# One shared-expert chunk ahead of the routed tiles, seven behind, and gathered rows summed tile by tile

**Trace summary.** One profiled execution on the slowest core, in us unless ns is written; L12 is line 12 of the kernel. 1 busy time (PEld: TensorE's weight loads), 2 busy tenths in 40 slices (PEclk: granted clock), 3 DMA queues, 4 the chain that ended last, 5 costly groups with the idle time before them and its releaser, 6 DMA issues.

```text
span 2081.1 us, 34546 instructions
## 1 busy us (share of the span) xinstructions
PE 1754.2 (84%) x11590; PEld 646.3 (31%) x11590; DVE 916.4 (44%) x3060; ACT 1485.5 (71%) x1735; POOL 568.1 (27%) x683
## 2 busy tenths in 40 slices
PE   4898988889888888888999997788889789987870
PEld 1222222122212221121343443222323356665630
DVE  4244343223301101010477786456666556456546
ACT  3998999999999999999544445788879234433320
POOL 2231222212100000000013232442752536265065
PEclk9999999999999999999999997999999989998995
DMA  4544454444311010100003122331341223343212
GB/s 108 170 133 137 133 182 133 140 173 133 128 28 31 25 32 24 32 24 16 1 19 108 41 81 72 123 114 47 117 162 47 61 81 114 102 120 102 71 51 58
DMA packets 145236, 180.69 MB, mean 87 GB/s; under 512 B 18971, under 2 KB 118683, under 8 KB 139163
## 3 DMA queue, kind: packets, MB, share of 16 engines
q1 hardware_dynamic: 130771, 116.93, 19.4%
q0 software_dynamic: 14240, 60.84, 8.2%
HBM read 79.27 MB, written 98.44 MB: 85 GB/s over the span
## 4 chain that ended last, share of the span: by engine, by line
PE 44%; ACT 25%; issue 13%; DVE 12%; POOL 4%; DMA 1%; DVEq 0%; SPq 0%; POOLq 0%; ACTq 0%
ACT PR L830 23%; PE PS L1024 11%; PE PS L1089 6%; PE PS L1066 5%; PE PS L1004 5%; PE PS L1038 4%; PE PS L1106 3%; PE PS L944 2%; PE PS L1154 2%; PE PS L1096 2%; POOL PR L785 1%; POOL WT L785 1%; DVE YN L1697 1%; DVE PR L1672 1%; DVE YN L1274 1%
## 5 line engine op out<-in xcount | busy, mean ns | idle before, releaser
L830 ACT ACTIVATE PR<-PS 128x1536 f32<-128x1536 f32 (+1 forms) x972 | 1195.5, 1408 | 82.4 <-PE PS L1004 81.4
L1024 PE MATMUL PS<-PR,VG 128*32 128x512 f32 (+3 forms) x5632 | 717.1, 588 | 31.2 <-POOL PR L765 17.0
L1004 PE MATMUL PS<-QG,KG 32*128 32x512 bf16 (+4 forms) x2816 | 376.3, 377 | 124.6 <-ACT PR L830 104.6
L1004 PEld LDWEIGHTS PS<-QG,KG 32*128 32x128 bf16 (+1 forms) x2816 | 95.2, 92 | 668.4 <-ACT PR L830 548.8
L1321 DVE COPY OSB<-PS 128x512 f32<-128x512 f32 x32 | 22.1, 691 | 440.5 <-PE PS L1024 440.4
L1024 PEld LDWEIGHTS PS<-PR,VG 128*32 128x32 f32 x5632 | 118.2, 109 | 218.1 <-issue 185.0
L721 POOL MEMSET VG<- 128x1024 f32 x37 | 35.1, 950 | 516.8 <-PE PS L1024 516.8
L1066 PE MATMUL PS<-PR,MW 128*128 128x512 f32 x304 | 159.0, 607 | 16.9 <-DVE PR L1672 15.5
L897 ACT ACTIVATE PR<-PS,b 128x512 f32<-128x512 f32 x128 | 87.4, 686 | 114.8 <-PE PS L1038 114.7
L746 POOL TENSOR_TENSOR SQ<-QKF 128x512 bf16<-128x512 f32 (+1 forms) x22 | 29.7, 1351 | 446.8 <-issue 217.2
L1089 PE MATMUL PS<-MW,KG 128*128 x316 | 138.3, 520 | 12.9 <-DVE KG L1657 3.7
(11 more groups left out here) (213 smaller groups left out, 1856.1 us busy)
## 6 DMA issues: line engine op xcount, KB each, us to landing
expert_rows<-WT POOLq DMA_DIRECT2D x42, 1024.0 KB, 5.6
KG<-k_rows SPq DMA_DIRECT2D x64, 256.0 KB, 3.2
KG<-k_rows SPq DMA_DIRECT2D x32, 512.0 KB, 3.9
KG<-expert_rows SPq DMA_DIRECT2D x158, 64.0 KB
expert_rows<-KG SPq DMA_DIRECT2D x158, 64.0 KB
QG<-q_rows SPq DMA_DIRECT2D x64, 128.0 KB, 3.4
QG<-q_rows SPq DMA_DIRECT2D x32, 256.0 KB, 4.9
q_rows<-PT SPq DMA_DIRECT2D x16, 192.0 KB, 2.8
```

Source lines behind the costliest of these rows:

```text
L830: act.activation(PR[:, at:at + n, :], PS[:, bank:bank + n, :], ACT.Exp, scale=LAYERS[a].scale).then_inc(exped, 1)
L1004: last = pe.matmul(PS[:, slot(e) + n, col:col + CHUNK - off], KG[k][r0:r0 + rows, h // L.hps, kt * P:(kt + 1) * P], QG[k][r0:r0 + rows, h ...
L1024: last = pe.matmul(PS[32 * h:32 * h + 32, ACC, off:CHUNK], VG[:, v, kt, h, :], PR[:, (TB.at[u] + h) % RINGS[a], col:col + CHUNK - off], st ...
```

**Starting point.**

| What | Value |
|---|---|
| Time, median of 3 runs | 2076.36 us (2072.25 to 2076.36) |
| Profiled execution: its own time, its span | 2082.88 us, 2081.1 us |
| Busy share of the span: PE, DVE, ACT, POOL | 84%, 44%, 71%, 27% |
| Causal attention's last exponentials (L830) | end before 1620 us |
| Index of batch 1 written (L1413) | in 1570 to 1580 us |
| Index of batch 2, of batch 3 written | in 1690 to 1700, in 1740 to 1750 us |
| First share's gathers (L785) | in 1820 to 1920 us |
| Busy in 1840 to 1860 us: PE's expert product (L1089), DVE's L1697 | 7.42 us (x16), 5.63 us (x16) |
| Busy in 1800 to 1820 us: PE's expert product (L1089), DVE's L1697 | 10.28 us (x25), 0 |
| DVE's waits for gathered rows at L1697 after 1985 us | 8.0 us in 3 waits, longest 3.7 us |

**Computes.**

```python
# last layer, H = 128, I = 176, E = 16, K = 4, NS = 2
smask = ...                                   # the best 2 of 4 groups of experts
_, topk_idx = jax.lax.top_k(jnp.where(smask, sfc, 0.0), K)
topk_w = jnp.take_along_axis(scores, topk_idx, axis=1)
topk_w = topk_w / (topk_w.sum(-1, keepdims=True) + 1e-20)
act = silu(g) * u                             # per routed expert
y = jnp.einsum('tei,ehi,te->th', act, down_proj, combine_w)
y = y + silu(x @ shared_gate_w.T) * (x @ shared_up_w.T) @ shared_down_w.T
```

**Modification.** The shared expert's chunk 0 stays ahead of the expert tiles and chunks 1 to 7 come behind them. For chunks 1 to 6 (`SHARED_LAST`) the gathered rows are weighed straight into the buffer YSH, the first with a plain multiplication, and the shared output is added to it afterwards (Y1). For chunks 0 and 7 the shared output is copied into YSH first. The weighing is a step of its own (Z), one for each token tile of four operations, where it was the first part of Y2 with sixteen. Batch 1's scatters no longer wait for attention's last tick, the logits of chunk 6 wait for the first expert tile's last step, the routing steps of batch 2 come first in the queue, and `order()` lets background steps in three times per iteration of the loop over chunks 1 to 7, with 3, 4 and 4 units between, instead of once with 11.

```diff
--- before.py
+++ after.py
@@ -58,7 +58,8 @@
 ZERO_ROWS = 16 * P
 SHARE_ROWS = tuple(-(-(E1 * cap + n * P) // ZERO_ROWS) * ZERO_ROWS for cap, n in zip(CAPS, SHARE_TILES))
 ZEROS = sum(SHARE_ROWS) // ZERO_ROWS
-SHARED = ((0, 4), (4, CHUNKS))
+SHARED = ((0, 1), (1, CHUNKS))
+SHARED_LAST = range(1, CHUNKS - 1)
 XGS, YTS = 6, 4
 LOOK = 2
 ROUTES = ((E0, 2, 1e-8), (E1, CHOSEN, 1e-20))
@@ -195,10 +196,8 @@
 
     kind = step[0]
     dve = {"N": 7, "P1": 4, "P2": 4, "P3": 4, "P4": 4, "F": 5, "D": 6, "E": 4, "W": 4, "Q": 5, "R": 5, "Y2": 5, "Y3": 5,
-           "L": 2, "G": 5, "B": 4, "T": 4, "Y1": 4, "I": 8, "J": 5, "K": 3, "H": 16}
-    pool = {"S": 11 if step[1] < 2 else 22, "VG": 7, "U": 5, "A": 5}
-    if kind == "Y2" and step[1] == 1 and step[3] == 0:
-        return 16, 0
+           "L": 2, "G": 5, "B": 4, "T": 4, "Y1": 4, "I": 8, "J": 5, "K": 3, "H": 16, "Z": 4}
+    pool = {"S": 11 if step[1] < 2 else 22, "VG": 7, "U": 4, "A": 5}
     if kind in ("N", "P1", "P2", "P3") and step[1] == 2 or kind == "G" and step[3] == 1:
         return 0, 0
     if kind == "S" and lead_in(*step[1:3]):
@@ -272,7 +271,7 @@
     for m in range(2):
         for c in range(CHUNKS):
             src = ("W", 1, c) if m == 0 else ("P1", 3, c)
-            add(("L", m, c), (src, 8), *([(("G", m, c // 2 - 1, 1 + ROUTE_PARTS[m]), 0)] if c >= 2 else []))
+            add(("L", m, c), (src, 8), *([(("T4", 0), 0)] if (m, c) == (1, CHUNKS - 2) else []), *([(("G", m, c // 2 - 1, 1 + ROUTE_PARTS[m]), 0)] if c >= 2 else []))
             if c % 2:
                 b = c // 2
                 add(("G", m, b, 0), (("L", m, c - 1), 6), (("L", m, c), 6))
@@ -294,8 +293,7 @@
                 for n in range(KT):
                     for k in range(CHOSEN):
                         former = ("U", 1, b, n, k - 1) if k else ("U", 1, b, n - 1, CHOSEN - 1)
-                        add(("U", 1, b, n, k), (("I", 1, b, PARTS["I"] - 1), 6), *([(former, 0)] if n or k else []),
-                            *([(("tick", 1, PHASES[1][1] - 1), 4)] if (b, n, k) == (1, 0, 0) else []))
+                        add(("U", 1, b, n, k), (("I", 1, b, PARTS["I"] - 1), 6), *([(former, 0)] if n or k else []))
                 if b == SHARES[SHARE_OF[b]][-1]:
                     add(("H", 1, b), (("J", 1, b), 2))
                     add(("K", 1, b), (("H", 1, b), 24))
@@ -304,18 +302,23 @@
             if m == 0:
                 add(("Y1", m, c), (("Y0", m, c), 6), *([(("Y2", m, c - 1, 5), 0)] if c else []))
                 add(("Y2", m, c, 0), (("Y1", m, c), 8))
-            else:
-                add(("Y1", m, c), (("Y0", m, c), 6))
-                for q in range(CT):
-                    for k in range(CHOSEN):
-                        former = ("A", 1, c, q, k - 1) if k else ("A", 1, c, q - 1, CHOSEN - 1) if q else ("A", 1, c - 1, CT - 1, CHOSEN - 1)
-                        add(("A", 1, c, q, k), (("T4", SHARE_AT[SHARE_OF[c // 2] + 1] - 1), 12), *([(former, 0)] if c or q or k else []),
-                            *([(("Y2", 1, c - 2, 0), 0)] if c >= 2 else []))
-                add(("Y2", m, c, 0), (("Y1", m, c), 8), (("A", 1, c, CT - 1, CHOSEN - 1), 30), *([(("Y2", m, c - 1, 5), 0)] if c else []))
-            parts("Y2", m, c)
-            if m == 0:
+                parts("Y2", m, c)
                 add(("Y3", m, c, 0), (("Y2", m, c, 5), 4))
                 parts("Y3", m, c)
+            else:
+                add(("Y1", m, c), (("Y0", m, c), 6), *([(("Z", 1, c, CT - 1), 0)] if c in SHARED_LAST else []))
+    for c in range(CHUNKS):
+        for q in range(CT):
+            for k in range(CHOSEN):
+                former = ("A", 1, c, q, k - 1) if k else ("A", 1, c, q - 1, CHOSEN - 1) if q else ("A", 1, c - 1, CT - 1, CHOSEN - 1)
+                add(("A", 1, c, q, k), (("T4", SHARE_AT[SHARE_OF[c // 2] + 1] - 1), 12), *([(former, 0)] if c or q or k else []),
+                    *([(("Z", 1, c - 2, CT - 1), 0)] if c >= 2 else []))
+            add(("Z", 1, c, q), (("A", 1, c, q, CHOSEN - 1), 14), *([] if c in SHARED_LAST else [(("Y1", 1, c), 2)]),
+                *([(("Z", 1, c, q - 1) if q else ("Z", 1, c - 1, CT - 1), 0)] if c or q else []))
+    for c in range(CHUNKS):
+        add(("Y2", 1, c, 0), (("Y1", 1, c), 4), (("Z", 1, c, CT - 1), 2), *([(("Y2", 1, c - 1, 5), 0)] if c else []))
+        parts("Y2", 1, c)
+    queue.sort(key=lambda entry: entry[0][0] not in ("G", "I", "J") or entry[0][1:3] != (1, SHARES[1][0]))
 
     steps, at, now, bank, free = [], {}, 0, [0], [0, 0]
 
@@ -385,8 +388,9 @@
                         until([(("Y0", m, i // NT[m] - 2), 0)])
                     emit(("down", m, i))
                 free[0] = max(free[0], now) + 3
-                background()
-                now += 7 if m == 0 else 11
+                for length in (7,) if m == 0 else (11,) if n == 0 else (3, 4, 4):
+                    background()
+                    now += length
             if m and n == 0:
                 until([(("Y0", 1, c1 - 1), 0)])
                 for i in range(-3 - XGS, SHARE_AT[-1]):
@@ -1681,30 +1685,40 @@
                     if m == 0:
                         ins = v.scalar_tensor_tensor(yn, PS[:, BG, :], 0.3, yn, ALU.mult, ALU.add)
                     else:
-                        ins = v.tensor_copy(YSH[:, tiles(c), :], PS[:, BG, :].rearrange("p (t m) -> p t m", t=CT))
+                        src = PS[:, BG, :].rearrange("p (t m) -> p t m", t=CT)
+                        if c in SHARED_LAST:
+                            ins = v.tensor_tensor(YSH[:, tiles(c), :], YSH[:, tiles(c), :], src, ALU.add)
+                        else:
+                            ins = v.tensor_copy(YSH[:, tiles(c), :], src)
                     ins.then_inc(emptied, 1)
                 if kind == "Y2":
                     _, m, c, k = step
                     if k == 0:
                         v.wait_ge(emptied, BANK["Y1", m, c])
-                    if k == 0 and m == 1:
-                        if c:
-                            v.wait_ge(finished[1], c)
-                        for q in range(CT):
-                            t = c * CT + q
-                            v.wait_ge(gathered[c % 2][q], 16 * CHOSEN * (c // 2 + 1))
-                            for n in range(CHOSEN):
-                                step_done(v.scalar_tensor_tensor(YN[:, q, :], GA[c % 2][:, q, n, :], WK[:, t, n:n + 1],
-                                                                 YN[:, q, :] if n else YSH[:, t, :], ALU.mult, ALU.add))
-                        v.nop().then_inc(combined, 1)
+                    y = YN[:, :, :] if m == 0 else YSH[:, tiles(c), :]
                     if k < 4:
-                        go_on(step[0:3], statistics(1, c, lambda q: YN[:, q, :]), k == 3)
+                        go_on(step[0:3], statistics(1, c, lambda q: y[:, q, :]), k == 3)
                     if k == 4:
-                        step_done(normalise(1, c, YN[:, :, :], YN[:, :, :]))
+                        step_done(normalise(1, c, y, y))
                     if k == 5:
-                        v.tensor_tensor(X[:, tiles(c), :], X[:, tiles(c), :], YN[:, :, :], ALU.add).then_inc(finished[m], 1)
+                        v.tensor_tensor(X[:, tiles(c), :], X[:, tiles(c), :], y, ALU.add).then_inc(finished[m], 1)
                         if m == 0:
                             v.wait_ge(finished[0], c + 1)
+                if kind == "Z":
+                    _, _, c, q = step
+                    t = c * CT + q
+                    if q == 0 and c not in SHARED_LAST:
+                        v.wait_ge(emptied, BANK["Y1", 1, c])
+                    v.wait_ge(gathered[c % 2][q], 16 * CHOSEN * (c // 2 + 1))
+                    for n in range(CHOSEN):
+                        if n == 0 and c in SHARED_LAST:
+                            last = v.tensor_scalar(YSH[:, t, :], GA[c % 2][:, q, n, :], WK[:, t, n:n + 1], None, ALU.mult)
+                        else:
+                            last = v.scalar_tensor_tensor(YSH[:, t, :], GA[c % 2][:, q, n, :], WK[:, t, n:n + 1], YSH[:, t, :],
+                                                          ALU.mult, ALU.add)
+                        step_done(last)
+                    if q == CT - 1:
+                        v.nop().then_inc(combined, 1)
                 if kind == "Y3":
                     _, m, c, k = step
                     go_on(step[0:3], statistics(0, c, x_tile(c)), k == 3)
```

**Effect.** New time over old: 0.9844, so faster.

The changed kernel takes 2044.06 us (2040.28 to 2045.3) against 2076.36: a ratio of 0.9844, with an interval of 0.9825 to 0.9864, that is 28 to 36 us less. The profiled execution took 2040.28 us, with a span of 2038.5.

The account below looks back on a forecast made before the run. The prediction took three serial pieces to set the end: shared chunks on PE, batch 1's scatters before the tiles, and the last gathers. Its sum was 36 + 13 - 5 - 4 = 40 us, 2076 - 40 = 2036 us, range 2014 to 2062.

Parts of the forecast that it names:

- What bounds the stretch: Between attention and end: shared chunks on PE to 1653.8 us, batch 1's scatters to 1670.9, then tiles and the gather tail.
- the 83 us that were forecast: Tail behind the tiles: gathers take 83 us anyway, while seven shared chunks on PE need 57 us.
- The start, 36 us gained: Between attention and tiles: with three chunks moved and batch 1's scatters starting during attention, tiles start some 36 us earlier.
- the charge for masks delayed on POOL: In attention: scatters delay attention's masks on POOL, charged at 5 us.
- The finer sums, 13 us: In the tile stage: steps of four operations recover about 13 of 21.4 us that PE waited behind blocks of sixteen.
- the charge of 4 us for routing work: In the tile stage: routing work on DVE now meets the tiles, charged at 4 us.
- The tail stays as long: Behind the tiles: the tail of gathers keeps its length, so no gain or loss was counted.
- The way to the other side: On in-order DVE, combining steps placed before rows land stall tiles' gating, up to 59 us, about 2108 us; slower: 0.07.

**Why the prediction was right, and where its terms were off.**

The main cause of the 32 us is that the expert tiles start earlier, which takes both moves: shared chunks behind the tiles, and the second batch's scatters inside attention. Counted from the first scatter, the first expert product (the first matmul of the routed tiles) came at 184.5 us in place of 213.6, 29.1 us earlier. With all the rest of the change but neither move the kernel took 2062.9 us and that product came at 218.1, with only the chunks moved 2062.9 and 209.7, with only the scatters moved 2071.8 and 223.7, with both 2044.1. Two things stood between attention and the first tile side by side, POOL's scatters and PE's shared chunks, and taking one away left the other. The second cause is the finer sums: with sixteen operations in one step instead of four the kernel took 2062.0 us, and the tile stage 301.4 us, where it had been 301.9 before the change and 288.7 with it. The tail behind the tiles gave 7.2 us back.

Point by point (attention, tile stage and tail are stages of one profiled execution each, the first counted from the first scatter):

- **What bounds the stretch.** The prediction said that the tiles wait for the scatters' end and the four chunks, and that the tail of gathers sets the end whatever PE does there. The first was right in that both bind, as the four runs show, but one reading in it was wrong: it ended the shared chunks at 1653.8 us, 17 us before the last scatter started (1670.9). The chain of the kernel before goes on, as PE's timeline shows:

```profile
1667.13 1.09 PE L944 MATMUL PS<-ident,OT 128*128 128x128 f32 x4 [11.63 <-DVE LG L1594]
1669.68 3.78 PE L1066 MATMUL PS<-PR,MW 128*128 128x512 f32 x4 [1.47 <-ACT OT L923]
...
1673.80 1.02 PE L1066 MATMUL PS<-PR,MW 128*128 128x512 f32 x2
...
1677.61 0.41 PE L1083 MATMUL PS<-ident,KG 128*128 128x128 f32 x2 [1.52 <-ACT OT L923]
```

  PE waited 11.63 us for DVE, which had a normalisation and routing work to do, and the last shared products (L1066) ended at 1674.8. The first tile's rows were asked for at 1674.21, and its first work on PE (L1083, 1677.61) waited for the copy of the shared output. So the chunks ended last, with the scatters close beside them. By the prediction's reading early scatters alone would have gained up to 17 us of start; they gained none (223.7 against 218.1).

  In the tail the gathers took the 83 us that were forecast, from 1937.2 to about 2020, and PE was done with seven chunks before 2004.
- **The start, 36 us gained, 5 of it given back in attention.** The net came out close (31 forecast, 29.1 measured), in part by luck, for both parts were too small: the time from the last exponential to the first tile fell by 43.4 us, and attention got 14.3 us longer. The step that was mis-sized is the charge for masks delayed on POOL: 5 us against 14.3. The prediction looked at batch 1's scatters only. The change also spaces all scatters by 4 units of the list instead of 5, and so batch 0's, which were already there, delayed masks too: with batch 1's scatters behind attention the stage was still 6.4 us longer (7.1 with the chunks put back as well). With 5 units and all else kept, attention was 1.3 us longer than before, in place of 14.3, but 6.5 us came back behind it, and the whole kernel took 2036.2 us, 5 to 8 us less. Batch 0's 32 scatters stand beside 47 attention ticks in the list with 4 units and beside 57 with 5. A scatter comes round on POOL each 1.28 us and a tick's exponentials take 0.93 us (eight in 7.44 us), so 41 us of scatters, and the masks besides, meet an estimated 44 us of ticks in place of 53. That this crowding is how the spacing works is inferred; that the spacing lengthens attention is shown.
- **The finer sums, 13 us, less 4 for routing work.** The 13 were right: undoing them alone lengthened the tile stage by 12.7 us. Little of the charge of 4 us for routing work showed, as the stage is 13.2 us shorter; no run moved the routing work alone.
- **The tail stays as long.** That failed, by 7.2 us. After the last gathered tile is summed, DVE has two normalisations left, 6.2 us each, where it had one. In the changed kernel (DVE's timeline; the line of L1717 is the last sum, L1704 ends a chunk):

```profile
2020.97 1.51 DVE L1717 SCALAR_TENSOR_TENSOR VG<-WT,WK,VG 128x128 f32<-128x128 f32 x4
2022.63 0.69 DVE L1704 TENSOR_TENSOR X<-X,VG 128x512 f32<-128x512 f32 x1
...
2028.86 0.69 DVE L1704 TENSOR_TENSOR X<-X,VG 128x512 f32<-128x512 f32 x1
...
2035.08 0.69 DVE L1704 TENSOR_TENSOR X<-X,VG 128x512 f32<-128x512 f32 x1
```

  In the kernel before, chunk 6 was finished (2057.08) before the last gather was issued (2067.8):

```profile
2057.08 0.69 DVE L1705 TENSOR_TENSOR X<-X,YN 128x512 f32<-128x512 f32 x1
...
2070.82 1.13 DVE L1697 SCALAR_TENSOR_TENSOR YN<-WT,WK,YN 128x128 f32<-128x128 f32 x3
...
2077.72 0.69 DVE L1705 TENSOR_TENSOR X<-X,YN 128x512 f32<-128x512 f32 x1
```

  It is not DVE's load ahead of that: without the normalisation of chunks 1 to 3 the kernel took 2043.9 us and the tail was 107.5 us in place of 108.0. In that kernel DVE stood idle for 3.14 us, waiting for rows, with four chunks still to normalise. With four chunks ahead of the tiles the tail was 100.9 us in both runs that had it. The order in which the list gives DVE the last steps remains as the likely cause, read from the timelines and not tried by itself.
- **The way to the other side, sums that stall the tiles while their rows are on the way, up to 59 us.** It happened only slightly: from 1790 to 1900 us DVE waited 7.3 us for gathered rows, in four waits of at most 2.5, and PE's waits for DVE at the tiles' transposes were 3.9 us in all from 1796 to 1900, where the kernel before had 21.4 in the like stretch.

So the forecast of 2036 us, 8 below the 2044.06 measured, holds errors of both signs: the charge for masks was 9.3 us too low and the tail 7.2 us longer, while the gross gain of the start was 7.4 us larger and the tile stage 4.2 us better than forecast. Together that is 5 of the 8 us; the other 3 lie between the sum of the stages (35.1) and the medians (32.3).

**What to carry to other kernels.**

When a stage starts behind two things that run side by side on different engines, price the removal of both together: each alone can be worth little, and what it wins at the start can be lost elsewhere. Follow the chain to the stage's first instruction before saying which of the two ended last, and look for waits inside each. A spacing constant in a static list acts on every step of its kind, also on those that the change was not about, so look for the old ones among them before charging the new. In a tail that is paced by one queue, count what the other engine still has to do after the last item arrives, for an engine with time to spare does not help if its list puts that work last.

**What the runs showed of the hardware.**

- An indirect scatter or gather of 128 rows holds POOL for 0.96 to 0.98 us and comes round each 1.26 to 1.28 us, with 0.30 us of "issue" between, while its data lands 2.2 us (scatter) or 2.5 us (gather) after the issue in the changed kernel (medians). The Trainium skill says in "Perfetto Trace Analysis", section "DMA Instruction — SWDGE (GPSIMD)", that such a row ends when the descriptors are written and not when the data has moved; both are longer than the 0.96 us row, which agrees with it.
- Small DMAs beside a large one came late: with 1408 KB of weights issued 1.56 us ahead, the first tile's load of 64 KB took 10.82 us, where PE worked on it 3.4 us after the issue in the kernel before; and in the kernel with the scatters 5 units apart, where the weights were issued at 1618.90, a scatter's data took 8.14 us to land from a start at 1623.30.
- The first scatter starts anywhere from 1455.5 to 1464.8 us in the eight profiled executions, though the list is the same up to it. From that mark on, two kernels with one and the same list (the changed one, and the one without three normalisations) agree within 1.5 us in each stage.
